# Order of the third pair of taps and of the token turn in the first feed-forward stage of an eight-stage block

## Time and profile before

| what | value |
| --- | --- |
| time, median of 3 runs (lowest to highest) | 2343.36 us (2340.88 to 2345.25) |
| profiled execution: its own time, span | 2341.45 us, 2339.6 us |
| TensorE busy | 1921.6 us (82% of the span) |
| VectorE busy | 1702.8 us (73%) |
| ScalarE busy | 1145.4 us (49%) |
| GpSimd busy | 995.4 us (43%) |

### The profile page before, as it was taken

One profiled execution on the slowest core, in us unless ns is written; L12 is line 12 of the kernel. 1 busy time (PEld: TensorE's weight loads), 2 busy tenths in 40 slices (PEclk: granted clock), 3 DMA queues, 4 the chain that ended last, 5 costly groups with the idle time before them and its releaser, 6 DMA issues. The chain is left out here.

```text
span 2339.6 us, 45525 instructions
## 1 busy us (share of the span) xinstructions
PE 1921.6 (82%) x13714; PEld 1632.1 (70%) x13714; DVE 1702.8 (73%) x3944; ACT 1145.4 (49%) x3006; POOL 995.4 (43%) x1173
## 2 busy tenths in 40 slices
PE   3998476667888699999988999458889688878997
PEld 2776465655666499999975666358888466658997
DVE  2555899967999756556548889567777599977775
ACT  2332577755666533333326666333333366655554
POOL 0000133324666344444435556367777366642221
PEclk7999789987999899999999999769999899998998
DMA  5000000001000000000010000000000100000002
GB/s 171 1 0 16 3 0 0 0 25 44 1 0 0 18 1 1 0 0 0 0 38 1 0 0 0 19 0 1 0 0 1 36 1 0 0 0 2 0 0 73
DMA packets 27291, 26.60 MB, mean 11 GB/s; under 512 B 2545, under 2 KB 26437, under 8 KB 27205
## 3 DMA queue, kind: packets, MB, share of 16 engines
q1 hardware_dynamic: 27205, 25.54, 3.5%
HBM read 21.34 MB, written 4.19 MB: 11 GB/s over the span
## 5 line engine op out<-in xcount | busy, mean ns | idle before, releaser
L1350 POOL TENSOR_TENSOR L_prob<-L_raw,L_inv 128x512 f32<-128x512 f32 x192 | 205.1, 1068 | 289.7 <-DVE L_inv L1166 289.7
L1739 POOL TENSOR_TENSOR L1f_hid_lo<-L1f_hid,L1f_hid_hi 128x256 fp32r<-128x256 f32 x160 | 118.0, 742 | 221.2 <-ACT L1f_hid_hi L1700 221.2
L84 PE MATMUL ps<-L1f_xt_hi,L1f_w_hi 128*128 128x256 f32 x640 | 185.2, 289 | 0.3 <-DVE L1f_w_lo L1385 0.3
L1264 ACT ACTIVATE L_pt<-ps 128x512 f32<-128x512 f32 x192 | 114.8, 598 | 143.1 <-PE ps L1003 139.0
L1694 ACT ACTIVATE L1f_gate<-ps 128x256 f32<-128x256 f32 x160 | 61.6, 385 | 250.8 <-PE ps L84 250.8
L84 PE MATMUL ps<-L1f_xt_hi,L1f_w_lo 128*128 128x256 f32 x640 | 180.9, 283 | 0.0
L84 PE MATMUL ps<-L1f_xt_lo,L1f_w_hi 128*128 128x256 f32 x640 | 180.9, 283 | 0.0
L1149 DVE TENSOR_REDUCE L_neg_max<-ps 128x8 f32<-128x616 f32 x192 | 152.6, 795 | 35.0 <-PE ps L987 33.9
L1618 DVE TENSOR_TENSOR L1f_hid<-L1f_gate,ps 128x256 f32<-128x256 f32 x160 | 67.2, 420 | 140.6 <-ACT L1f_gate L1694 140.6
L84 PE MATMUL ps<-L3f_xt_hi,L3f_w_hi 128*128 128x256 f32 x512 | 149.4, 292 | 5.5 <-DVE L3f_w_lo L1385 5.5
L1971 ACT ACTIVATE L3f_act<-ps,expert_b 128x256 f32<-128x256 f32 x256 | 107.6, 471 | 91.1 <-PE ps L84 91.1
(11 more groups left out here) (346 smaller groups left out, 6785.9 us busy)
## 6 DMA issues: line engine op xcount, KB each, us to landing
x_resid<-in_x SPq DMA_DIRECT2D x1, 4096.0 KB, 17.0
out_x<-x_resid SPq DMA_DIRECT2D x1, 4096.0 KB, 13.5
w_ffn<-in_w_t SPq DMA_DIRECT2D x2, 1024.0 KB, 8.7
w_ffn<-in_expert_w SPq DMA_DIRECT2D x2, 1024.0 KB, 6.5
ctx_t<-in_ctx_t SPq DMA_DIRECT2D x1, 1232.0 KB, 5.4
L0x_hq_tok<-in_ctx SPq DMA_DIRECT2D x1, 1232.0 KB
w_att<-in_W_qv SPq DMA_DIRECT2D x1, 1024.0 KB, 5.4
w_ffn<-in_experts_gate SPq DMA_DIRECT2D x2, 512.0 KB, 4.5
```

Source lines behind the costliest of these rows:

```text
L84: last = pe.matmul(out, lhs[a], rhs[b], start=start and i == 0, stop=stop and i == 2)
L1264: a.activation(pt[:, m, :, t * P:(t + 1) * P], c.ps[:, PT_BANK + n % 2, :].rearrange("p (i s) -> p i s", i=NP), ACT.Copy).then_inc(pt_done, 1)
L1350: g_.tensor_tensor(prob[:, n, 0:HC * C64].rearrange("p (h s) -> p h s", s=C64), src[:, :, 0:C64], by.broadcast_to([P, HC, C64]), ALU.mult)
L1739: g.tensor_tensor(hid_s[1][:, r, :], hid[:, r, :], hid_s[0][:, r, :].bitcast(F32), ALU.subtract).then_inc(hid_lo_done, 1)
```

```diff
@@ TensorE, bit_ffn.step
                         if exists(e):
                             turn_h(e, q, 1)
+                    if k == 3:
                         if exists(f):
                             turn(f, q)
-                    if k == 3 and exists(e):
-                        back(e, 0)
+                        if exists(e):
+                            back(e, 0)
@@ VectorE, bit_ffn.step
                 if exists(b):
                     conv(b, p, 1)
+                if exists(b):
+                    conv(b, p, 2)
                 if exists(f):
                     quantise_x(f, q)
-                if exists(b):
-                    conv(b, p, 2)
-                if exists(f):
-                    xt_low(f, q)
                 if exists(e):
                     amax_h(e, q, 1)
+                if exists(f):
+                    xt_low(f, q)
                 if exists(b - 2):
                     add_y(b - 2, p, 0)
@@ ScalarE, bit_ffn.step
-                    if k == 2 and exists(f):
+                    if k == 3 and exists(f):
                         a.wait_ge(norm.turned, upto(f, 1))
```

More of the change, by code:

```diff
@@ L671, in step @@
                     conv(b, p, 1)
-                if exists(f):
-                    quantise_x(f, q)
                 if exists(b):
@@ L676, in step @@
                 if exists(f):
-                    xt_low(f, q)
+                    quantise_x(f, q)
                 if exists(e):
                     amax_h(e, q, 1)
+                if exists(f):
+                    xt_low(f, q)
                 if exists(b - 2):
```

## The result

| | before | after |
| --- | --- | --- |
| time, median | 2342.12 us (4 runs, 2339.44 to 2345.25) | 2359.03 us (4 runs, 2356.87 to 2359.27) |
| profiled execution: its own time, span | 2341.45 us, 2339.6 us | 2356.87 us, 2355.0 us |
| VectorE busy in the span | 1702.8 us | 1688.4 us |

What follows compares the result with a forecast made beforehand. VectorE was taken to bound the stage: 1.34 us saved against a 1.5 us wait gave +0.15 us a step, TensorE +0.2; 0.35 us x 16 steps, about +5.6 us, gave 2349 us, range 2339 to 2359.

Steps and rivals of the forecast that it cites:

- Slower: Whole kernel: the case of a longer time than before, beyond the within-0.2% case; chance 0.47.
- no change: Whole kernel: the case of a time within 0.2% of the kernel before; chance 0.38.
- VectorE bounds the stage: Changed stage, 275 to 494 us: VectorE busy 210.03 of 219 us, TensorE only 150.27, ScalarE 166.12.
- a stall of about 1.34 us a step: Second operation of the tokens' scale on VectorE: its wait for GpSimd's rounding goes, saving about 1.34 us a step.
- a wait before the third pair of taps: VectorE idles until ScalarE, after copying back-turned values, centres tile 4: about 1.2 us, taken as 1.5 us a step.
- the rest, TensorE's late products and its clock: Next batch's first products come over 1 us later; at low clock part reaches VectorE, put at 0.2 us a step.
- the sum: Over the stage: 0.15 us a step net on VectorE plus 0.2 from TensorE, 0.35 us x 16 steps, about +5.6 us.
- the prediction's way for this wait: TensorE's turn ahead of turning back delays the next batch's products, then centring and SiLU; at low clock it reaches VectorE.

## Why the direction of the prediction was right and its size too small

The forecast was 5.6 us more, 2349 us with a range of 2339 to 2359; measured were 16.9 us more, 2359.03 us, at the very edge of that range. "Slower" had been given a chance of 0.47, little more than the 0.38 of no change.

The main cause of the 16.9 us: the new order of VectorE, the engine that bounds this stage, trades a stall for longer waits. With VectorE's order alone changed, and the turn of the tokens and the copy of its high part where they were, the kernel took 2357.6 us, practically the 2359.0 us of the whole change, at a granted clock of 0.90 between 275 and 480 us, the same as before the change. In twelve steady steps the stall behind GpSimd gave back 15.7 us, and 24.6 us of idle time until ScalarE had centred a tile came in; with 3.5 us of lost overlap the twelve steps became 12.3 us longer.

Point by point:

- That VectorE bounds the stage was right: it was busy 210.03 of 219 us before. It is so no longer; 185.38 of 219 us after.
- That the change removes a stall of about 1.34 us a step was right. The second operation of the tokens' scale went from 1474 to 169 ns, 1.31 us a step. In the trace before it ended within 0.03 us of GpSimd's rounding (320.68 and 320.65 us). The Trainium skill, page "SBUF — State Buffer", section "SBUF: two separate sides", says that GpSimd and a VectorE instruction that uses two ports or reads two inputs from SBUF share one pair of ports, which the first to start holds for its whole instruction while the other is blocked. The trace agrees, as an operation that takes 0.17 us in the changed kernel took 1.25 us while GpSimd's ran; whether it used two ports no run here shows.
- That this gain is eaten by a wait before the third pair of taps (`conv(b, p, 2)`) was right, and 1.5 us a step was near: it measured 1.39 us (16.7 us in twelve steps). ScalarE centres tile 4, which this pair needs, only after rounding the hidden values and copying the back-turned ones, 1.2 and 1.0 us, and VectorE has only the second pair, about 1.6 us, to fill that.
- That the rest, TensorE's late products and its clock, reaches VectorE with 0.2 us a step is the step that failed. It measured 0.95 us: 0.66 us of waits before other pairs (7.9 us in twelve steps) and 0.29 us of overlap that is lost where VectorE no longer runs without a break, which the sum had not at all. The waits before other pairs come from the next batch's first products, which stand behind the tokens' low part (`xt_low`) and the turning back (`back`): with turning back moved behind these products they shrank to 1.8 us, and the time to 2352.1 us, at a still lower granted clock (0.83 against 0.86). With idle transposes in TensorE's gaps, which raised the clock to 0.98, they all but went as well. So the prediction's way for this wait, late products at a low clock, was right, and taking away either of the two removed it; its price was more than three times too low.
- The sum took each of 16 steps alike. The start of the stage lost 4.4 us by itself. There quantising, turn, copies and products follow each other with nothing beside them, and VectorE waits 1.65 us for the high part of the tokens where it had waited 0.28 us; waits of 0.90, 1.19 and 1.81 us in the steps behind it are new too. The 0.35 us a step of the sum held nothing of that.

The clock's part was tested with idle transposes, whose output is not read, in TensorE's gaps. In the changed kernel they raised the granted clock between 275 and 480 us from 0.86 to 0.98, ended the long waits (1.81 us became 1.08 to 1.18 us), and brought the time to 2345.9 us, 1.0011 of the kernel before. But the kernel before with such transposes in its own gap took 2335.3 us; in its profile the stage gained 4.7 us, 4.4 of them from a shorter stall behind GpSimd. With the clock held up in both (0.98 and 0.97), the changed one is slower still, by 11 us in the medians (ratio 1.0049) and by 5.5 us in the stage of the two profiles. Taken from the 16.9 us, or from the 15.6 us of the stage, this leaves about 6 us for the clock by the medians and 10 by the profiles. By the medians alone that part is not clear of noise: the intervals are 1.0052 to 1.0087 as the kernels stand and about 1.003 to 1.007 with the transposes. A comparison of single runs lies between the two readings: at a mean granted clock of 0.931 over the whole program, one run of the kernel before took 2347.93 us and one of the changed kernel 2356.87 us, 8.9 us more. How large each share is stays open; 4 us of the difference between the two kernels with transposes lie outside the stage, where nothing was edited.

That the wait before the third pair hangs on the copy on ScalarE in front of it was shown only in part. With that copy moved behind the centring of tiles 4 and 5 the wait fell from 16.7 to 10.4 us, and with transposes in TensorE's gaps as well to 2.6 us, but the kernels took 2361.9 and 2356.2 us, at granted clocks of 0.83 and 0.91: TensorE's later work was held up, and the idle time moved to the low part of the tokens (16.6 us). So the wait is one link of a ring of engines, and shortening it at one place was no gain.

## What to carry to other kernels

When an instruction is moved ahead on the bounding engine to escape a stall, price the new place by what its operand still has to go through on the other engines' queues; here a stall of 1.31 us a step was exchanged for 2.05 us of waits. Count as well the start of the pipeline, where nothing fills such a wait, and look at what the move does to the gaps of TensorE: of the nine falls of its clock between 290 and 480 us, four lasted 7 to 10 us after the change, and one before. A control with the clock held up in both kernels is needed before a loss is put down to the clock: idle transposes alone made the old kernel 9 us faster.

## What was not expected of the hardware

In one step of the changed kernel TensorE's granted clock fell to the lower level behind two gaps of 1.70 and 1.50 us with four transposes between them, and stayed there from 313 to 323 us, though TensorE had work for most of that time; in the next step two gaps of 1.71 and 1.58 us left it at the full level. In the kernel before it fell behind one gap of 2.7 us and was back after less than 4 us. And idle transposes, work that no result needs, were worth 13 us in the changed kernel and about 9 us in the kernel before.
